# Loading only x and layer 0's first weights before the first node phase, and computing edge keys within layer 0

**Profiler page.** How to read it: one execution, slowest core, us unless ns; L and a number is a source line. 1 busy time by engine, 2 the same in 40 slices (tenths; PEclk the granted TensorE clock), 3 DMA queues, 4 the chain that set the end, 5 groups by cost and what they waited for, 6 DMA issues and landing times. The chain is left out here.

```text
span 8238.3 us, 174484 instructions
## 1 busy us (share of the span) xinstructions
PE 5867.1 (71%) x43699; PEld 4990.6 (61%) x43699; DVE 5163.6 (63%) x12025; ACT 2568.6 (31%) x6191; POOL 5211.6 (63%) x5420
## 2 busy tenths in 40 slices
PE   5888888888655555555546666989877777777773
PEld 4777777777544444444434445888756666666661
DVE  4333333333455555555579994999757777777775
ACT  1111111111233333333345553444323333333320
POOL 3777777777477777777754441444347777777760
PEclk9999999999755555555555555999855555555555
DMA  3444444444222222222223321666422233233320
GB/s 96 122 126 122 122 122 126 122 122 123 66 68 67 67 67 67 67 67 67 67 86 107 111 105 41 210 206 205 140 77 82 82 83 83 82 82 82 83 70 8
DMA packets 633198, 802.45 MB, mean 97 GB/s; under 512 B 295416, under 2 KB 444270, under 8 KB 626678
## 3 DMA queue, kind: packets, MB, share of 16 engines
q1 hardware_dynamic: 431704, 458.26, 18.5%
q0 software_dynamic: 150432, 258.62, 11.1%
q10 hardware_dynamic: 50830, 82.24, 3.2%
HBM read 646.08 MB, written 153.20 MB: 97 GB/s over the span
## 5 line engine op out<-in xcount | busy, mean ns | idle before, releaser
L1135 POOL DMA_INDIRECT work<-p_tab,idx x3136 | 2969.0, 947 | 1227.3 <-issue 950.5
L1171 PE MATMUL bank<-rows,stack_all 64*128 64x128 f32 x6272 | 1622.9, 437 | 728.2 <-DVE stack_all L1304 727.4
L1171 PEld LDWEIGHTS bank<-rows,stack_all 64*128 64x128 f32 x6272 | 1393.9, 324 | 894.9 <-DVE stack_all L1304 600.3
L1586 POOL DMA_INDIRECT cells<-msg_all,idx_e x1564 | 1497.4, 957 | 547.8 <-issue 474.2
L1323 DVE TENSOR_TENSOR work<-work,bank 128x512 f32<-128x512 f32 x784 | 539.3, 688 | 1425.0 <-DMA work<-p_tab,idx 1421.5
L1601 PE MATMUL bank<-rows,stack_all 32*128 32x64 f32 x3136 | 767.1, 422 | 902.1 <-ACT stack_all L1624 902.1
L1601 PEld LDWEIGHTS bank<-rows,stack_all 32*128 32x128 f32 x3136 | 696.2, 323 | 983.5 <-ACT stack_all L1624 732.8
L1185 PEld LDWEIGHTS bank<-onehot,msg_all 128*128 128x128 f32 (+1 forms) x6272 | 1071.6, 277 | 188.4 <-issue 178.2
L1185 PE MATMUL bank<-onehot,msg_all 128*128 128x32 f32 (+1 forms) x6272 | 1176.3, 351 | 13.0 <-DVE onehot L1387 9.2
L1236 ACT ACTIVATE msg_all<-work 128x512 f32<-128x512 f32 x392 | 246.9, 630 | 1751.3 <-DVE work L1323 1746.9
L1827 PE MATMUL bank<-work,msg_all 128*128 128x192 bf16 x2401 | 438.5, 358 | 336.4 <-POOL work L1814 301.3
(11 more groups left out here) (221 smaller groups left out, 8604.2 us busy)
## 6 DMA issues: line engine op xcount, KB each, us to landing
work<-idx_t SPq DMA_DIRECT2D x343, 448.0 KB, 4.3
cells<-fill_row ACTq DMA_DIRECT2D x98, 796.2 KB
parts<-cells SPq DMA_DIRECT2D x49, 1592.5 KB, 6.6
stack_all<-dst_f SPq DMA_DIRECT2D x1176, 64.0 KB
work<-p_tab,idx POOLq DMA_INDIRECT x3136
stack_all<-in_feat_cols SPq DMA_DIRECT2D x784, 64.0 KB
work<-in_edge SPq DMA_DIRECT2D x392, 128.0 KB
cells<-msg_all,idx_e POOLq DMA_INDIRECT x1564
```

The lines of the kernel that those rows point to most:

```text
L1135: pool.indirect_dma_start(z[q][:, j * hid:(j + 1) * hid], None, p_tab[layer], bass.IndirectOffsetOnAxis(ap=idx[q][:, j:j + 1], axis=0))\
L1171: mm = nc.tensor.matmul(bank[q % 2][:, j * hid:(j + 1) * hid], stack[q][0:depth, j * P:(j + 1) * P], rows[q][0:depth, 0:hid], start=True, ...
L1586: pool.indirect_dma_start(cells, bass.IndirectOffsetOnAxis(ap=idx_e[q][0:n, j:j + 1], axis=0), row_buf[q][0:n, j * ROW:(j + 1) * ROW], Non ...
```

**Timings so far.**

| what | value |
|---|---|
| time, median of 3 runs | 8223.87 us (8213.76 to 8224.45) |
| the profiled execution: its time / its span | 8240.08 us / 8238.3 us |
| mean granted TensorE clock | 0.677 of full speed |
| busy: PE / DVE / ACT / POOL | 71% / 63% / 31% / 63% |
| indirect gathers of layers 0 and 3 (L1135) | 3136, mean 947 ns |

**Reference program.**

```python
edge_index = jnp.stack([src, dst])
h = jnp.maximum(_layernorm(x, axis=-1), 0.0)
x = x + _L0_gnn_ref(h, src, dst, edge_attr_32, ...)   # mlp of [h[src], h[dst], edge], summed by dst
h = jnp.maximum(_layernorm(x, axis=-1), 0.0)
x = x + _L1_gnn_ref(h, edge_index, edge_attr_64, ...) # relu(h[dst] + edge), summed by src
h = jnp.maximum(_layernorm(x, axis=-1), 0.0)
x = x + _L2_gnn_ref(h, edge_index, ...)               # mlp of [h[src], h[dst]], summed by dst
h = jnp.maximum(_layernorm(x, axis=-1), 0.0)
x = x + _L3_gnn_ref(h, edge_attr_32, src, dst, ...)   # softmax over all edges as weights
```

**Change tried.** The first block now loads x and the three tiles of layer 0's first weights alone. The indices are loaded by SyncE at the start of the node phase, and all other weights (40) and biases (4) by GpSimd there, on GpSimd's queue; GpSimd's long memsets (accumulators, the row of zeros) move there too. The bases are found by VectorE behind its chunks of the node phase, and their trip through DRAM is issued by GpSimd. The folding of weights comes behind the chunks on TensorE and ScalarE. The register `widest` is read after the node phase. The edge keys become a generator, of which VectorE takes four steps behind each group of the first three iterations (12 groups) of layer 0's edge pass.

```diff
+KEYS_EACH = 4
...
         @block.scalar
...
             act.dma_start(xv[:, 0:whole, :],
-                          t["x"][0:whole * P, :].rearrange("(t p) d -> p t d", p=P)).then_inc(s_w, 16)
-            with nc.allow_non_contiguous_dma(reason="a column of weights"):
-                for to, of in weights:
-                    act.dma_start(to, of).then_inc(s_w, 16)
+                          t["x"][0:whole * P, :].rearrange("(t p) d -> p t d", p=P)).then_inc(s_x, 16)
+            for to, of in weights[:FIRST]:
+                act.dma_start(to, of).then_inc(s_x, 16)
             act.wait_ge(s_zero, 10)
-            for to, of in biases:
-                act.dma_start(to, of).then_inc(s_w, 16)
...
+            act.wait_ge(s_x, 16 * (FIRST + 2))
...
                 else:
...
+                    run(pe, [(0, h_turned), (0, first_layer)])
+                    pe.wait_ge(s_wt, 8)
+                    hold(pe)
                     for l, k, h, at in FOLDED:
                         mm = nc.tensor.transpose(bank[2][0:D, at:at + k], w_agg[l][0:k, 0:D], ident[0:k, 0:k])
...
-                    run(pe, [(0, h_turned), (0, first_layer)])
...
                 if done is None:
-                    edge_keys()
+                    first_bases()
+                    scale_weights()
+                    last_bases()
...
+                if done is None:
+                    rows_of = lambda a: a.rearrange("g e -> (g e)").rearrange("(p n) -> p n", p=P)
+                    with nc.allow_non_contiguous_dma(reason="a column of weights"):
+                        for to, of in weights[FIRST:]:
+                            pool.dma_start(to, of).then_inc(s_w, 16)
+                    for to, of in biases:
+                        pool.dma_start(to, of).then_inc(s_w, 16)
+                    pool.dma_start(rows_of(dst_f), rows_of(t["dst_cols"])).then_inc(s_cast, 16)
+                    for tile, value in ((acc, 0.0), (zero_row, 0.0), (deg, 0.0)):
+                        nc.gpsimd.memset(tile[:, :], value).then_inc(s_const, 1)
+                    pool.wait_ge(s_const, CONSTS + 3)
+                    nc.gpsimd.memset(hT[D:D + 2, :], 1.0).then_inc(s_const, 1)
+                    pool.wait_ge(s_const, CONSTS + 4)
+                    pool.wait_ge(s_dc, 11)
+                    hold(pool)
+                    pool.dma_start(base_d.rearrange("(p c) -> p c", c=4), bint).then_inc(s_bd, 16)
+                    pool.dma_start(span_d.rearrange("(p c) -> p c", c=4), sint).then_inc(s_bd, 16)
+                    pool.wait_ge(s_bd, 32)
+                    hold(pool)
+                    pool.dma_start(base_row[:, :], base_d[None, :]).then_inc(s_bb, 16)
...
+                    pool.dma_start(base_b, base_d[None, :].to_broadcast((P, GROUPS))).then_inc(s_bb, 16)
+                    pool.wait_ge(s_bb, 48)
+                    pool.wait_ge(s_cast, 16)
...
+                elif layer == 0 and window is None:
+                    steps = edge_keys(dve)
+
+                    def next_keys(q, i):
+                        if isinstance(i, int):
+                            for _ in range(KEYS_EACH):
+                                next(steps, None)
+
+                    run(dve, [(0, pick), (0, plain_onehot), (1, add), (3, accumulate), (0, next_keys)], link)
...
+    node_phase(None, 0)
+    widest = nc.values_load(gm1[0:1, 1:2].bitcast(I32), min_val=0, max_val=NPAD)
     fits = widest
-    node_phase(None, 0)
```

More of the change, by code:

```diff
@@ L306, in _gnn @@
     s_zero, s_zt = sem("zeroed"), sem("sums_zeroed")
-    CONSTS = 19
+    CONSTS = 16
     s_keys, s_src = sem("key_steps"), sem("src_in")
+    s_x, s_wt = sem("x_in"), sem("weight_steps")
     weights, biases = [], []
@@ L338, in _gnn @@
         weights += [(rows[q][WIN:WIN + D_EDGE, 0:HID], t["L0_gnn_mW1"][2 * D:2 * D + D_EDGE, :])]
-    WEIGHTS = len(weights) + len(biases) + 2
+    FIRST = 3
+    WEIGHTS = len(weights) + len(biases) - FIRST
     whole = N_NODES // P
@@ L372, in _ @@
                 .then_inc(s_const, 1)
-            for tile, value in ((ones_c, 1.0), (ones_r, 1.0), (eps_c, LN_EPS), (acc, 0.0), (zero_row, 0.0), (deg, 0.0)):
+            for tile, value in ((ones_c, 1.0), (ones_r, 1.0), (eps_c, LN_EPS)):
                 nc.gpsimd.memset(tile[:, :], value).then_inc(s_const, 1)
@@ L378, in _ @@
             pool.wait_ge(s_const, CONSTS)
[L379 to L383, removed]
         @block.sync
         def _(sp):
[L387 to L400, removed]
+            sp.wait_ge(s_x, 16 * (FIRST + 2))
         @block.scalar
@@ L405, in _ @@
             act.dma_start(xv[:, 0:whole, :],
-                          t["x"][0:whole * P, :].rearrange("(t p) d -> p t d", p=P)).then_inc(s_w, 16)
-            with nc.allow_non_contiguous_dma(reason="a column of weights"):
-                for to, of in weights:
-                    act.dma_start(to, of).then_inc(s_w, 16)
+                          t["x"][0:whole * P, :].rearrange("(t p) d -> p t d", p=P)).then_inc(s_x, 16)
+            for to, of in weights[:FIRST]:
+                act.dma_start(to, of).then_inc(s_x, 16)
             act.wait_ge(s_zero, 10)
-            for to, of in biases:
-                act.dma_start(to, of).then_inc(s_w, 16)
-            act.dma_start(xv[0:rest, whole, :], t["x"][whole * P:N_NODES, :]).then_inc(s_w, 16)
-            act.wait_ge(s_w, 16 * WEIGHTS)
+            act.dma_start(xv[0:rest, whole, :], t["x"][whole * P:N_NODES, :]).then_inc(s_x, 16)
+            act.wait_ge(s_x, 16 * (FIRST + 2))
         @block.vector
@@ L425, in _ @@
                 nc.vector.memset(w_pq[l][D:D + 1, 0:hid_of[l]], 0.0).then_inc(s_zero, 1)
[L426 to L462, removed]
+            dve.wait_ge(s_zero, 10)
     def hold(eng):
@@ L749, in tables_out @@
                     a.then_inc(pq_out.sem, 1)
[L751 to L758, removed]
                 if done == 3:
@@ L767, in _ @@
                               makes_pq and (lag, h_out), done == 2 and (lag, tables_out)])
+                if done is None:
+                    act.wait_ge(s_fold, 1)
+                    nc.scalar.activation(aggT, bank[2][0:D, 0:HID + D + D + 1], ACT.Copy).then_inc(s_fold_out, 1)
+                    act.wait_ge(s_fold, 2)
+                    nc.scalar.activation(b_sum[:, :], bank[3][0:1, HID + 2 * D:], ACT.Copy).then_inc(s_fold_out, 1)
+                    for l, k, h, at in FOLDED:
+                        nc.scalar.activation(w_sum[l][0:k, 0:h], bank[3][0:k, at:at + h], ACT.Copy)\
+                            .then_inc(s_fold_out, 1)
             @block.vector
@@ L831, in _ @@
                                             ALU.mult).then_inc(s_tot, 1)
[L832 to L855, removed]
-                    then(nc.vector.tensor_scalar(kg, ky, float(P), None, ALU.mult))
-                    then(nc.vector.tensor_tensor(kg, dst_i[:, :], kg, ALU.subtract))
-                    then(nc.vector.tensor_copy(two[:, :, 1], kg))
-                    tile_of(kf, base_b)
-                    then(nc.vector.tensor_scalar(cells_at, kf[0:1, :], float(TILES), None, ALU.mult))
-                    y3 = ky.rearrange("p (g j) -> p g j", j=SUB)
-                    then(nc.vector.tensor_tensor(y3, y3, kf[:, :, None].to_broadcast((P, GROUPS, SUB)), ALU.subtract))
-                    then(nc.vector.tensor_scalar(ky, ky, float(TILES), None, ALU.mult))
-                    then(nc.vector.tensor_tensor(ky, ky, kx, ALU.add))
-                    pads = slice(LAST * SUB, GROUPS * SUB)
-                    then(nc.vector.tensor_scalar(kx[:, pads], dst_i[:, pads], float(N_NODES), None, ALU.is_lt))
-                    then(nc.vector.tensor_scalar(ky[:, pads], ky[:, pads], 1.0, None, ALU.add))
-                    then(nc.vector.tensor_tensor(ky[:, pads], ky[:, pads], kx[:, pads], ALU.mult))
-                    then(nc.vector.tensor_scalar(ky[:, pads], ky[:, pads], -1.0, None, ALU.add))
-                    then(nc.vector.tensor_copy(keys, ky))
-                    then(nc.vector.memset(by_j(kg, SUB - 1), 0.0))
-                    for j in range(SUB - 1):
-                        then(nc.vector.tensor_tensor(by_j(kg, j), by_j(ky, j), by_j(ky, j + 1), ALU.is_equal))
-                        for k in range(j + 2, SUB):
-                            then(nc.vector.tensor_tensor(ke, by_j(ky, j), by_j(ky, k), ALU.is_equal))
-                            then(nc.vector.tensor_tensor(by_j(kg, j), by_j(kg, j), ke, ALU.add))
-                    then(nc.vector.tensor_scalar(kg, kg, -float(TILES), -float(TILES), ALU.mult, ALU.add))
-                    then(nc.vector.tensor_tensor(adj, adj, kg, ALU.add))
@@ new lines, in first_bases @@
+                def first_bases():
+                    dve.wait_ge(s_dst, 80)
+                    for c in range(4):
+                        nc.vector.tensor_reduce(bmin[:, c:c + 1], gcols[c], AX.X, ALU.min).then_inc(s_dc, 1)
+                        nc.vector.tensor_reduce(bmax[:, c:c + 1], gcols[c], AX.X, ALU.max).then_inc(s_dc, 1)
```

(100 more changed lines are left out.)

**Forecast.** The prediction took a serial chain before layer 0's edge pass, then GpSimd's gathers, as bounds. From 8223.87 us it subtracted 40 us for the earlier edge pass and added 4 us for keys: about 8188 us, range 8170 to 8208 us.

**Effect.**

| | before | after |
|---|---|---|
| median of 20 runs | 8226.69 us (8202.23 to 8248.49) | 8203.48 us (8171.66 to 8225.37) |
| profiled execution, its span | 8238.3 us | 8199.4 us |
| first gather of layer 0 starts | 148.94 us | 102.74 us |
| 41st gather (first of the eleventh group) starts | 199.30 us | 167.58 us |
| last gather of layer 0 starts | 2114.42 us | 2083.40 us |

A forecast was written before the change was run, and what follows sets the result against it.

The forecast's parts named there:

- The first stage ends near 22 us: First block, loading x and layer 0's first weights: expected to end near 22 us; before, VectorE resumed at 45.86 us.
- The chunk loop comes 27 us earlier, and the phase ends so that the edge pass starts near 106 us: Node phase: chunk loop 27 us earlier, bases and folding done at 102 to 103 us, edge pass 40 us earlier.
- GpSimd's loads at 1.06 us each: Node phase: GpSimd issues 44 loads, about 47 us, then 17 us of memsets, and is ready near 87 us.
- The bases' trip of about 8 us: End of the node phase: the bases found by VectorE go through DRAM, taking about 8 us.
- The keys overrun their groups a little and four slots take that up, 4 us: Layer 0's first 12 groups: key steps slightly exceed VectorE's 3.2 us to spare a group; slots mostly absorb it, 4 us charged.
- The rival named for a slower kernel: Layer 0's edge pass: key steps hold up gathers for 34 us, front gains only 15 us: 8243 us; slower given 0.03.

**Why the prediction held, and which of its steps did not.**

The prediction was 8188 us, 8170 to 8208 us; the changed kernel took 8203.48 us. It forecast 36 us of gain and 23 us were measured between the medians (8226.69 and 8203.48 us, ratio 0.9968, 0.9956 to 0.998).

**The main cause.** The kernel is faster because loads that had stood in front of the first node phase now run beside it, and so the first gather of layer 0 starts at 102.74 us instead of 148.94 us, 46.2 us earlier. Of that, 14.5 us are lost again in the first ten groups, where the key steps lengthen the gathers: 40 gathers took 52.6 us instead of 38.1 us. The rest, 31 us, is still there at the last gather of the layer. Neither half does this alone. With only the keys moved into layer 0 and all loads left in front, the first gather came 18.2 us earlier and ten groups later 4.9 us were left. With the loads, the bases and the folding moved and the keys in line in a block of their own ahead of layer 0, the lead was 12.0 us and stayed that after ten groups, and the time was that of the kernel before (ratio 0.9999, 0.9982 to 1.0017). Together they give 31.7 us at that point, 15 us more than 4.9 and 12.0 us. This fits that in the kernel before a part of the keys ran beside the last chunk and its table stores (second step at 109.53 us, stores landed by 126.93 us), while in a block of their own all 34.2 us count. A kernel with the loads moved and the keys left right behind VectorE's chunks was not run, so how the gain divides between loads and keys is not shown.

**The first stage ends near 22 us** was too late: VectorE entered the node phase at 11.81 us. The issue of layer 0's first weights was held for 17.81 us before and 6.71 us after. The prediction put the stage's end behind the old hold, which ended at 19.64 us; that the hold fell because the index loads no longer ran beside x is likely and was not tried by itself.

**The chunk loop comes 27 us earlier, and the phase ends so that the edge pass starts near 106 us**: the loop's first transposes came 39.8 us earlier, its last 30.9 us, and the first loads of the edge pass stood at 99.79 us. In between the loop lost about 9 us to a conflict that the prediction did not have: GpSimd's memsets, moved into the phase, held up a scaling of VectorE for 9.99 us. With one memset put back into the first block the scaling took 4.73 us and the first gather came 4.94 us earlier. Two misses of opposite sign left the term at 46 us instead of 40 us.

**GpSimd's loads at 1.06 us each** were mis-sized: 44 loads took from 12.24 to 35.41 us, 0.53 us each. It cost nothing, as GpSimd was ready long before the bases. **The bases' trip of about 8 us** was right: VectorE waited 8.24 us for it.

**The keys overrun their groups a little and four slots take that up, 4 us** is the step that failed, in its mechanism. The sum asked whether VectorE had time for the keys, and it had: the waits ahead of the gathers did not grow. What it left out is that GpSimd, which sets the pace with a gather every 1.25 us, is itself slowed by what VectorE does in SBUF. With one key step a group instead of four, the loss was 13.6 us over 48 groups, so it was never a matter of room. Extra instructions set beside 48 gathers showed which ones: scalings from SBUF cost the gathers 10.7 us for 23.2 us of VectorE, operations on two SBUF operands 20.9 us for 42.8 us, scalings in PSUM nothing, and reductions nothing for 40.9 us (the 1.1 us of their stretch fell on gathers beside another scaling). The keys are mostly of the first two kinds, and their 34.2 us cost 14.5 us; the copies to bf16 among them were not tried by themselves. The rival named for a slower kernel, the keys holding up gathers for their full 34 us, was the right direction with the wrong cause and over twice the size.

**The sum.** By the trace 46.2 - 14.5 = 31.7 us, for a forecast of 40 - 4 = 36 us. That these are 4 us apart is in part luck: the start of the edge pass was put 6 us too late and the cost of the keys 10 us too low, and the two errors partly cancel. The 8 us between the trace's lead and the medians' 23 us lie within the interval (16 to 36 us) and behind layer 0: in seven profiles layer 1, which the diff does not touch, took 2901 to 2903 us or 2925 to 2927 us, and what decides between the two was not settled. With only the keys moved the timed runs were even 0.2% slower (1.002, 1.0004 to 1.0036) though the trace shows 6.7 us gained by the end of layer 0; this stays open.

**What to carry to other kernels.**

Work taken off the front of a kernel counts at the start of its first long stage, so compare there and again some groups in, not by the whole time, when runs spread by half a per cent. Before moving VectorE work beside a stage that GpSimd's indirect DMAs pace, ask not only whether VectorE has idle time but of what kind each instruction is: of scalings from SBUF to SBUF and of operations on two SBUF operands a little under half of the duration came back as longer gathers (10.7 of 23.2 us, 20.9 of 42.8 us), of scalings in PSUM and of reductions nothing. The other way round, a long memset on GpSimd belongs where VectorE has nothing to scale: here one held a scaling up and cost the stage about 5 us.

**What the runs showed of the hardware.**

- An indirect gather of GpSimd took 0.94 us alone and up to 2.6 us beside one VectorE operation of 1.8 us on two SBUF operands, though only 0.30 us stood between gathers as ever. Beside reductions from SBUF it kept 0.94 to 0.95 us.
- GpSimd memsets following each other held a VectorE scaling, 0.17 us elsewhere, for 9.99 us, over parts of two long memsets and a short one between them, until the first gap. Operations of VectorE on two SBUF operands ran beside a memset at their usual 0.62 to 0.63 us. The Trainium skill, page SBUF — State Buffer, section Who interferes with whom, says that whichever starts first keeps the shared pair for its whole instruction and that a two-operand operation contends only with a GpSimd instruction that reads SBUF; both agree with these rows, except that the scaling outlasted more than one memset.
- Issuing small loads took GpSimd 0.53 us each, about what most of them took on ScalarE's queue in the kernel before (0.45 to 0.62 us).
